# Second graph-attention layer: an add on GpSimd, a one-operation leaky ReLU on VectorE, and three of eight units instead of one of three

**Profiler page.** The page is one execution under the profiler, slowest core; times in us unless marked ns, Lnnn a source line. Parts: engine busy times, 40 slices in busy tenths (PEclk is TensorE's granted clock), DMA queues, the critical chain, the costliest instruction groups (busy, mean ns, idle before and its releaser), DMA issues. The chain is left out here.

```text
span 2078.1 us, 20029 instructions
## 1 busy us (share of the span) xinstructions
PE 1571.7 (76%) x6956; PEld 647.9 (31%) x6956; DVE 1582.0 (76%) x1548; ACT 1169.9 (56%) x1164; POOL 200.9 (10%) x108
## 2 busy tenths in 40 slices
PE   4995757776457877587788878763955869999985
PEld 2662423332222323322222222222432333333332
DVE  5334338889769999799999999965088976888873
ACT  2660156764339999298888988850013953444432
POOL 0000057767200000000000000000000000000000
PEclk9998879999879999699999999985976988999998
DMA  7100022122110101144444545430002434555531
GB/s 292 56 1 22 0 46 67 62 66 71 58 42 31 41 31 41 61 142 152 152 132 152 163 152 163 130 88 23 0 1 102 162 112 149 165 171 166 171 122 41
DMA packets 65113, 197.28 MB, mean 95 GB/s; under 512 B 8995, under 2 KB 13230, under 8 KB 61166
## 3 DMA queue, kind: packets, MB, share of 16 engines
q1 hardware_dynamic: 65014, 196.01, 29.3%
HBM read 167.48 MB, written 28.51 MB: 94 GB/s over the span
## 5 line engine op out<-in xcount | busy, mean ns | idle before, releaser
L1293 ACT ACTIVATE l_E<-l_ps 128x1024 f32<-128x1024 f32 x256 | 252.7, 1013 | 30.9 <-PE l_ps L1242 30.7
L1287 ACT ACTIVATE l_ps<-l_X,l_ad 128x1024 f32<-128x1024 f32 x171 | 191.3, 1118 | 38.8 <-DVE l_X L1312 28.4
L838 DVE TENSOR_TENSOR_SCAN l_hs<-l_dA,l_state,l_dBu 128x512 f32<-128x512 f32 x128 | 156.8, 1266 | 54.3 <-POOL l_dBu L582 39.0
L1842 PE MATMUL l_acc<-l_W,l_hW 128*128 128x512 f32 x384 | 187.7, 612 | 12.5 <-DVE l_W L1982 6.0
L1092 ACT ACTIVATE l_t<-l_masked,l_ad 128x2048 bf16<-128x2048 f32 x96 | 183.8, 1962 | 21.7 <-PE l_masked L1077 14.0
L1239 PE MATMUL l_ps<-l_rows,ident_b 128*128 128x512 bf16 x512 | 159.3, 393 | 44.5 <-DMA l_BT<-l_masks 33.4
L1253 PE MATMUL l_acc<-l_E,l_V 128*32 128x512 f32 x1024 | 141.7, 626 | 57.9 <-ACT l_E L1293 36.7
L1931 ACT ACTIVATE l_U<-l_ps,l_e 128x1024 f32<-128x1024 f32 x96 | 106.8, 1113 | 138.5 <-PE l_ps L1831 138.5
L1982 DVE TENSOR_TENSOR l_W<-l_U,adjT 128x1024 f32<-128x1024 f32 x96 | 117.4, 1223 | 63.5 <-ACT l_U L1931 63.1
L1312 DVE SCALAR_TENSOR_TENSOR l_X<-adjT,w_L_eW,l_AS 128x1024 f32<-128x1024 f32 x128 | 157.1, 1278 | 5.2 <-DMA l_AS<-l_as_rows 5.2
L1312 DVE SCALAR_TENSOR_TENSOR l_X<-adjT,w_L_eW,x_nat 128x1024 f32<-128x1024 f32 x128 | 157.3, 1278 | 0.2 <-ACT l_ps L1287 0.2
(11 more groups left out here) (336 smaller groups left out, 2639.8 us busy)
## 6 DMA issues: line engine op xcount, KB each, us to landing
l_BT<-l_masks SPq DMA_DIRECT2D x128, 512.0 KB, 3.5
l_mk<-l_masks SPq DMA_DIRECT2D x96, 512.0 KB, 3.5
adjT<-in_adjT SPq DMA_DIRECT2D x16, 1024.0 KB, 5.7
l_bc<-l_b_rows SPq DMA_DIRECT2D x64, 256.0 KB, 3.1
l_masks<-l_neg SPq DMA_DIRECT2D x16, 512.0 KB, 2.9
l_masks<-l_BT SPq DMA_DIRECT2D x16, 512.0 KB, 3.7
l_masks<-l_rows SPq DMA_DIRECT2D x8, 512.0 KB, 2.6
l_masks<-x_nat SPq DMA_DIRECT2D x8, 512.0 KB, 2.6
```

The lines of the kernel that those rows point to most:

```text
L838: v.tensor_tensor_scan(hs[:, g % HR, cb, :], dA[:, (CB * g + cb) % AR, :], dBu[:, g % 2, cb, :], state[:, g % DS, cb:cb + 1], ALU.mult, AL ...
L1287: act.activation(ps[:, g % PR, :, :].rearrange("p q c -> p (q c)"), X[:, g % XR, :], ACT.Prelu, bias=ad[:, jb, h:h + 1], alpha=0.2).then_i ...
L1293: act.activation(E[:, g % ER, :], ps[:, g % PR, :, :].rearrange("p q c -> p (q c)"), ACT.Exp).then_inc(s_e, 1)
L1842: mm = pe.matmul(acc[:, q, :], hW[:, jb, :], W[:, g % 2, ds(q * CH, CH)], start=jb == 0, stop=jb == NB - 1, skip_group_check=True)
```

**Old kernel.**

| | before |
|---|---|
| time, median of 3 runs | 2080.11 us (2077.7 to 2082.83) |
| the profiled execution's own time | 2079.89 us |
| its span | 2078.1 us |
| busy over the span | TensorE 1571.7, VectorE 1582.0, ScalarE 1169.9, GpSimd 200.9 us |
| granted TensorE clock, mean | 0.912 |
| the attention of this layer | about 876 to 1376 us of the span |
| a mask transfer of this layer, 512 KB, from issue to landing | 3.5 us, median |

**Task.**

```python
h = (x @ W.T).reshape(n, H, D)                      # n = 2048, H = 8, D = 16
a_src = jnp.einsum('nhd,hd->nh', h, attn_src)
a_dst = jnp.einsum('nhd,hd->nh', h, attn_dst)
attn = a_src[:, None, :] + a_dst[None, :, :]
attn = attn + adj_matrix[:, :, None] * edge_W[:, 0] + edge_b
mask = (adj_matrix > 0)[:, :, None]
attn = jnp.where(mask, attn, -jnp.inf)
attn = jnp.where(attn >= 0, attn, ALPHA * attn)     # ALPHA = 0.2
attn = jax.nn.softmax(attn, axis=1)
h_out = jnp.einsum('ijh,jhd->ihd', attn, h).reshape(n, H * D)
```

**Change tried.** Three of every eight units (96 of 256) now have their leaky ReLU on VectorE, instead of one of every three (85). For these units GpSimd first adds the a_dst scalar to the half row of a_src, into two buffers `l2_ASD`; VectorE adds the adjacency term in place, and its leaky ReLU is one operation, the larger of 0.2 x and x, straight to PSUM. The other units are made as before, with two logit buffers instead of three, since only ScalarE's units use them. The slope buffer and its semaphore are gone.

```diff
@@ -1171,19 +1171,19 @@
 
 
     with ExitStack() as ctx:
-        LEAKY_ON_VECTOR = (0, 0, 1)
-        PR, XR, ER, BR = 3, 3, 3, 2
+        LEAKY_ON_VECTOR = (0, 0, 1, 0, 0, 1, 0, 1)
+        PR, XR, ER, BR, DR = 3, 2, 3, 2, 2
         NU = H2 * UNITS
         AS0 = k.sb(ctx, "l2_AS", [P, N])
         AS = (AS0[:, :], k.x[:, :, :].rearrange("p b f -> p (b f)"))
         X = k.sb(ctx, "l2_X", [P, XR, HALF])
-        Y = k.sb(ctx, "l2_Y", [P, HALF])
+        ASD = k.sb(ctx, "l2_ASD", [P, DR, HALF])
         E = k.sb(ctx, "l2_E", [P, ER, HALF])
         BT = k.sb(ctx, "l2_BT", [P, BR, N], BF16)
         sums = k.sb(ctx, "l2_sums", [P, CH])
         rden = k.sb(ctx, "l2_rden", [P, NB])
-        names = ("zeroed", "cleared", "logits", "slope", "leaky_act", "leaky_vec", "shifted", "exp", "weighed", "acc_copied", "turned_back", "rden", "head_out")
-        s_z, s_cl, s_x, s_sl, s_la, s_lv, s_add, s_e, s_pv, s_ac, s_tb, s_rd, s_ho = (k.sem("l2a_" + n) for n in names)
+        names = ("zeroed", "cleared", "logits", "both_sums", "leaky_act", "leaky_vec", "shifted", "exp", "weighed", "acc_copied", "turned_back", "rden", "head_out")
+        s_z, s_cl, s_x, s_asd, s_la, s_lv, s_add, s_e, s_pv, s_ac, s_tb, s_rd, s_ho = (k.sem("l2a_" + n) for n in names)
         s_as = [k.sem("l2a_as_rows%d" % n) for n in range(2)]
         s_bt = [k.sem("l2a_mask%d" % n) for n in range(BR)]
         on_vector = [g % len(LEAKY_ON_VECTOR) in [n for n, on in enumerate(LEAKY_ON_VECTOR) if on] for g in range(NU)]
@@ -1284,7 +1284,7 @@
                     act.wait_ge(s_x, g + 1)
                     if g >= PR:
                         act.wait_ge(s_e, g - PR + 1)
-                    act.activation(ps[:, g % PR, :, :].rearrange("p q c -> p (q c)"), X[:, g % XR, :], ACT.Prelu, bias=ad[:, jb, h:h + 1], alpha=0.2).then_inc(s_la, 1)
+                    act.activation(ps[:, g % PR, :, :].rearrange("p q c -> p (q c)"), X[:, (g - vec_before[g]) % XR, :], ACT.Prelu, bias=ad[:, jb, h:h + 1], alpha=0.2).then_inc(s_la, 1)
 
                 def exps(g):
                     act.wait_ge(s_add, g + 1)
@@ -1299,6 +1299,19 @@
                         leaky(g + 2)
                     exps(g)
 
+            @block.gpsimd
+            def _(pool):
+                for g in range(NU):
+                    if not on_vector[g]:
+                        continue
+                    h, jb, half = of(g)
+                    n = vec_before[g]
+                    if vec_before[h * UNITS] == n:
+                        pool.wait_ge(s_as[h % 2], 16 * (h // 2 + 1))
+                    if n >= DR:
+                        pool.wait_ge(s_lv, n - DR + 1)
+                    pool.tensor_scalar(ASD[:, n % DR, :], AS[h % 2][:, ds(half * HALF, HALF)], ad[:, jb, h:h + 1], None, ALU.add).then_inc(s_asd, 1)
+
             @block.vector
             def _(v):
                 v.wait_ge(s_z, 1)
@@ -1307,22 +1320,22 @@
                     h, jb, half = of(g)
                     if g % UNITS == 0:
                         v.wait_ge(s_as[h % 2], 16 * (h // 2 + 1))
-                    if g >= XR:
-                        wait_leaky(v, g - XR)
-                    v.scalar_tensor_tensor(X[:, g % XR, :], k.adj_rows(jb, half * HALF, HALF), w["L2_eW"][:, h:h + 1], AS[h % 2][:, ds(half * HALF, HALF)],
-                                           ALU.mult, ALU.add).then_inc(s_x, 1)
+                    n = vec_before[g]
+                    if on_vector[g]:
+                        v.wait_ge(s_asd, n + 1)
+                        out = rest = ASD[:, n % DR, :]
+                    else:
+                        if g - n >= XR:
+                            v.wait_ge(s_la, g - n - XR + 1)
+                        out, rest = X[:, (g - n) % XR, :], AS[h % 2][:, ds(half * HALF, HALF)]
+                    v.scalar_tensor_tensor(out, k.adj_rows(jb, half * HALF, HALF), w["L2_eW"][:, h:h + 1], rest, ALU.mult, ALU.add).then_inc(s_x, 1)
 
                 def leaky(g):
-                    h, jb, half = of(g)
-                    n = vec_before[g]
+                    x = ASD[:, vec_before[g] % DR, :]
                     v.wait_ge(s_x, g + 1)
-                    if n:
-                        v.wait_ge(s_lv, n)
-                    v.tensor_scalar(Y[:, :], X[:, g % XR, :], ad[:, jb, h:h + 1], 0.2, ALU.add, ALU.mult).then_inc(s_sl, 1)
-                    v.wait_ge(s_sl, n + 1)
                     if g >= PR:
                         v.wait_ge(s_e, g - PR + 1)
-                    v.scalar_tensor_tensor(ps[:, g % PR, :, :].rearrange("p q c -> p (q c)"), X[:, g % XR, :], ad[:, jb, h:h + 1], Y[:, :], ALU.add, ALU.max).then_inc(s_lv, 1)
+                    v.scalar_tensor_tensor(ps[:, g % PR, :, :].rearrange("p q c -> p (q c)"), x, 0.2, x, ALU.mult, ALU.max).then_inc(s_lv, 1)
 
                 def copy_sums(h):
                     v.wait_ge(s_pv, NB * (h + 1))
```

**Outcome.** The edit hardly moved the run time (+0.36%).

The changed kernel takes 2089.04 us (median of 11 runs, 2084.33 to 2094.58) against 2082.07 us of the kernel before in the same comparison: a ratio of 1.0036, 95% interval 1.0022 to 1.005. It is slower by 7.0 us. The attention of this layer, counted to the output of its last head, now runs to about 1391 us of the span instead of 1382. One of the four executions of the kernel without GpSimd work, further down, took 4283.73 us against 2045.2 to 2045.4 in the other three; its ratio is taken without it, and no run shows the cause.

The account below looks back on a forecast made before the run. VectorE, busy 480.5 of 500 us, was taken to bound the attention stage. It would save 49 us, 17 of them lost to waits, so the stage takes 32 us less and the kernel 2048 us, range 2030 to 2110.

Parts of the forecast that it names:

- What was saved: VectorE in the attention stage: slope operations gone, 63.4 us, less 14.2 for more leaky ReLUs, saves 49 us; busy 431.
- The 17: Attention stage: of VectorE's 49 us saved, 17 estimated lost to growing waits for exponentials and TensorE's wait for masks.
- the price of GpSimd's reading: Attention stage: cost to VectorE of GpSimd reading SBUF beside it; no cost in the forecast of 2048 us.
- The length of GpSimd's work: Attention stage: 96 GpSimd adds of 2.35 us, one wanted every some 4.9 us, with two buffers, so length hidden.
- a pair of scans in layer 1: Evidence against exclusion: scans said to read two SBUF tensors ran 2.46 us under a 2.35 us GpSimd operation, neither waiting.
- a slowing: GpSimd's SBUF reading slows VectorE in the attention stage: chance 0.15 for full exclusion, 0.2 for a partial slowing.
- a partial slowing: Attention stage: GpSimd's reading slows VectorE enough to eat most of the gain or a little more; chance 0.2.
- The prediction's strongest rival: Attention stage: GpSimd and VectorE exclude each other, each add holding about one operation, 123 us against 49, 2154 us; chance 0.15.

**Why the prediction was wrong.**

The prediction was 2048 us, 32 faster; the kernel became 7.0 us slower (2089.04 for 2082.07).

**The main cause.** GpSimd's adds read SBUF beside VectorE operations that read two SBUF tensors, and nearly every add (93 of 96) holds one of these back, by up to 0.9 us (the longest logit takes 2.167 us, the median 1.274). The 256 logits went from 1.278 to 1.503 and 1.520 us on the mean. With a memset in the add's place, which reads no SBUF, they are back at 1.278 us and the kernel takes 2045.34 us; with no GpSimd work at all it takes 2045.38. The adds alone, put on the kernel before, cost 62.6 us.

**What was saved was right.** The prediction took 49 us from VectorE, lost 17 of them again to waits on ScalarE and the masks, and so came to 2048 us. Without the adds VectorE is busy 430.2 us (431 had been worked out), the stage ends at 1346 us of the span instead of 1382, and the kernel takes 2045.38. The 17 was an estimate, and that it lies so near is in part luck: VectorE's waits for exponentials grew by 17.0 us (13.9 to 30.9), but all its idle time in the stage by 13 (23.5 to 36.7). What the waits for masks took of it is not shown.

**The step that failed** is the price of GpSimd's reading. What it does to VectorE was put at nothing in the likeliest case, on the strength of one overlap in layer 1, and it was 63 us of VectorE time: from 876 us to the end of the stage VectorE is busy 493.6 us, against 430.6 without GpSimd work. The length of GpSimd's work was called hidden, and that holds: VectorE waits 6.2 us for it in all, though an add takes 4.4 us and not the 2.35 of GpSimd's two-input operation in layer 1, from which its length was judged.

**What misled** was a pair of scans in layer 1 that ran its usual 2.46 us under a GpSimd operation of 2.35 us. The prediction said that the scans read two SBUF tensors. They do not. Of a scan's two tensors only `dBu` lies in SBUF; `dA` lies in PSUM, and so does `C`, by which the scans' output is multiplied afterwards (`k.ps` makes a tensor in PSUM):

```python
            dA = k.ps(pctx, "l1_dA", [P, AR, CH])
            C = k.ps(pctx, "l1_C", [P, CH])
```

The same layer before the change, with the shortest, median and longest operation in ns:

```profile
L838 DVE TENSOR_TENSOR_SCAN l_hs<-l_dA,l_state,l_dBu x128: 1253/1259/1284, 288.7 to 543.5; 128x512 f32<-128x512 f32 x128
L845 DVE TENSOR_TENSOR l_hs<-l_hs,l_C x64: 1190/1193/1222, 293.5 to 546.4; 128x1024 f32<-128x1024 f32 x64
```

No scan is stretched, and so the overlap is real, but it says nothing about an operation with two SBUF inputs. The prediction saw another difference, that a scan takes 1.23 us for 512 elements and a logit operation 1.28 us for 1024, and gave a slowing a chance of 0.35. The slower rate is not why the scans escape: the products with `C` take 1.19 us for 1024 elements, as fast as a logit, and 58 of the 64 ran wholly or in part beside a GpSimd operation, none of them over 1.222 us. What these and the scans have in common against the logits is the input in PSUM. No run moves that input to SBUF, so this rests on comparing the two layers, whose operations also differ in kind.

**The sum, mended.** From 876 us to the end of the stage VectorE's busy time rose from 481.9 to 493.6 us, 11.7 more: 63 us of holding against 51.3 saved (481.9 to 430.6 without the adds). Its idle time in the stage fell from 23.5 to 21.1 us: the waits for exponentials fell by 4.7 (13.9 to 9.2), 6.2 us of waiting for adds came, and the rest is in short gaps. So the stage is about 9 us longer. The profiled execution as a whole is 7.1 us longer, as what follows the stage took 1.7 us less and the stage began 0.5 us earlier, which nothing in the change explains.

**The range.** The range of 2030 to 2110 us held the time, but only because it was drawn wide for a partial slowing, which had a chance of 0.2; the forecast inside it had the wrong sign. The prediction's strongest rival was right in kind and too dear: it let each add cost a whole VectorE operation, 96 x 1.28 = 123 us, and the hold is 63 / 96 = 0.66 us an add on the mean. The hold goes with the columns that GpSimd works on: an add on 512 of the 1024 columns stretched a logit by 0.36 us where the full one did by 0.78, and the kernel took 2050.53 us.

The Trainium skill, "SBUF — State Buffer", section "Who interferes with whom", says that a VectorE instruction with two SBUF inputs contends with a GpSimd instruction that reads SBUF, and not with one that only writes it. The runs agree: 1.503 and 1.520 us a logit beside the reading add, 1.278 beside the memset. The prediction held the scans against this rule and let them decide; with one of their two tensors in PSUM they are no case of it.

**What to carry to other kernels.**

Before work goes from a busy VectorE to an idle GpSimd, ask which VectorE operations will run beside it: here each add that read 1024 columns of SBUF took 0.66 us from an engine that was to be relieved by 0.5 us an add (49 / 96), and a memset took nothing. An overlap without cost in another stage is evidence only for operations whose inputs lie in the same memories; whether a tensor lies in SBUF or PSUM stands where the kernel makes it, and a profile's row does not tell. The price also depends on slack: VectorE waited 31 us for exponentials in the kernel without the adds, so the first 20 us of holding were nearly free (26 us of it, with an add on half the columns, made the kernel 5 us longer), and what came on top was paid in full (63 us with the full add made it 44 us longer).

**What the runs showed of the hardware.**

- An add does not stop the operation that VectorE is running when it starts (stretched in none of the 96 adds); a later one is held, by 0.78 to 0.89 us where VectorE ran one two-input operation after another, and by 0.23 us where it had two short reads of PSUM between (the logit begun at 964.86 us).
- The hold is hidden in the length of the VectorE operation: the record shows a logit of 2.06 us and no idle time, so a list of waits does not show it. The median beside the mean, or the shortest and longest, does.
- GpSimd's add takes 2.84 to 6.06 us, with a median of 4.92, while a memset of the same size takes 0.95. The length follows the operation that is held: in all 93 cases the add ends 0.64 to 0.66 us after that operation. It is 2.8 to 3.8 us long when this is the first two-input operation that VectorE begins after the add has begun (43 adds), about 4.9 when it is the second (41) and about 6.05 when it is the third (9). The three adds that held nothing were under way while VectorE stood idle for about 2 us.
- The slope operation, which has one SBUF tensor as input and takes 0.745 us for 1024 elements, went to 1.52 us beside the adds; so a second SBUF input is not the only way to be held. The product of layer 1, also with one SBUF tensor as input, takes 1.19 us for 1024 elements and is not held; why the two differ is not settled by any run here.
